# Node phase behind layer 1 of a four-layer graph network: feature sums on ScalarE, the table's bias by TensorE with a copy by ScalarE, three groups interleaved on VectorE

## Chip, cores, metric

One core of one Trainium2 chip. The metric is the device time of one execution in microseconds (us), the median over the runs; lower is better.

## What is computed

A graph network of four layers over 12,500 nodes with 128 features and 200,000 edges, all in float32. Ahead of each layer stands a normalisation without learned factors, followed by a relu; each layer adds its result to `x`. The changed stretch is the end of layer 1 (a sum over edges that ends in a relu) and the beginning of layer 2:

```python
def _layernorm(x, axis=-1, eps=1e-05):
    m = jnp.mean(x, axis=axis, keepdims=True)
    v = jnp.var(x, axis=axis, keepdims=True)
    return (x - m) / jnp.sqrt(v + eps)
...
x = x + _L1_gnn_ref(h, edge_index, edge_attr_64, ...)   # relu(segment_sum(h[col] @ W_lin + ... , row))
h = jnp.maximum(_layernorm(x, axis=-1), 0.0)
x = x + _L2_gnn_ref(h, edge_index, edge_weight, ...)    # needs h[src] @ pw + pb for every edge; returns h + ...
```

So for every node this stretch needs: the relu of its edge sum added to `x`; the normalised, rectified `h`; `h` added back to `x` (layer 2 returns `h +` its result); and a table `h @ pw + pb`, from which layer 2 gathers a row for each edge.

## The kernel before

The program is a row of phases with a barrier of all engines behind each: a front phase, an edge phase for layer 0, a seam fix, `node_phase(0, 1)`, a scatter phase for layer 1, `node_phase(1, 2)`, and so on. Only `node_phase(post=1, pre=2)` is changed in what it does. `post` is the layer that ends in it, `pre` the one that it prepares.

**Tiling.** Nodes are padded to 128 x 98: 128 partitions with NT = 98 nodes each. They are worked in NG = 14 groups of GT = 7 nodes a partition, so a tile `N3` is 128 x 7 x 128 floats, 896 columns a partition, 448 KB. `k.X` holds `x` in on-chip memory throughout.

**Engines and order.** Each engine runs its own instruction stream in program order; semaphores tie them. `ch.link` issues an instruction and waits for its end; `ch.step` only counts it. In this phase, for each group g:

1. SyncE's queue (SP): `load(g)` brings seven tiles `part` from the seven partial sums `by_src` in DRAM (`SUMS` = 7, L658), into one of two buffers, once `rows_used` says that group g-2 has read it. `store(g)` writes the finished table tile (L670), once `tab_ready` says that it is there. The program order of the queue is load 0, load 1, then in each turn g: load(g+2), store(g). A wait in that queue holds all that stands behind it.
2. VectorE, `finish(g)`: sums the seven parts (L767 over three pairs at once, L768, L769, L772) and adds the relu to X (L773). `norm(g)`: `center` sums X over features (L782), makes the mean (L783), subtracts it (L784); `deviation` waits for ScalarE's squares, sums them (L789), forms variance + eps (L790), waits for ScalarE's root; then the reciprocal (L801), `h` (L804) and X + h (L809). Then `table(g-1)`: the matmul result plus the bias `pb`, from PSUM (L816).
3. ScalarE: `square(g)`, the Square over the tile (L874) and the Sqrt (L876); `transposed(g)`, the copy of the transposed `h` out of PSUM (L880).
4. TensorE: seven transposes of `h` (L959) into `psA`, then, once `hT` is copied, seven matmuls with `pw` (L965) into one of two `psC`.

So VectorE's order is finish(0), norm(0), finish(1), norm(1), table(0), finish(2), norm(2), table(1), ... and table(13) at the end. `cen`, `v7`, `r7`, `hT` exist once; `h`, `tab`, `psC` and `part` twice.

Of the kernel before, what the change touches and what calls it, by code (L numbers as in the profile page):

```python
# [17 lines left out]
P = 128  # L18
HEADS, HDIM = 4, 32
D = HEADS * HDIM  # L20
JC = 28
BUFS = 4
GT = 7
SUMS = 7
BIG = 1.0e38
EPS = 1e-5
# [39 lines left out]
def bc_mid(ap, n):  # L66

    return ap.unsqueeze(1).to_broadcast([ap.shape[0], n, ap.shape[1]])
# [514 lines left out]
def node_phase(nc, k, a, post, pre):  # L583
# [10 lines left out]
    with Phase(nc, f"n{post}{pre}") as ph:  # L594
# [17 lines left out]
        if post == 1:  # L612
            part = [ph.sb(f"part{q}", [P, SUMS, GT, D]) for q in range(2)]
            y2 = ph.sb("y2", N3)
            part_in = [ph.sem(f"part_in{q}") for q in range(2)]
        if post == 2:
            aT, uT = ph.sb("aT", [P, GT * P]), ph.sb("uT", [P, GT * P])
# [26 lines left out]
        @block.sync  # L644
        def _(sp):
            ph.give_credits(sp)

            def load(g):
                q = g % 2
                if post == 0:  # L650
                    if g >= 2:
                        sp.wait_ge(fsn_used, g - 1)
                    sp.dma_start(fsn[q][:, :, :], nodes(k.tab0s)[:, group(g), 0:D]).then_inc(fsn_in[q], 16)
                if post == 1:
                    if g >= 2:
                        sp.wait_ge(rows_used, g - 1)
                    for t in range(SUMS):
                        sp.dma_start(part[q][:, t, :, :], nodes(k.by_src[t][0:P * NT, :])[:, group(g), :]).then_inc(part_in[q], 16)  # L658

            def store(g):  # L660
                q = g % 2
                if pre is None:
                    sp.wait_ge(x_done, g + 1)
                    sp.dma_start(nodes(a["out"])[:, group(g), :], k.X[:, group(g), :]).then_inc(x_out, 16)
                else:
                    sp.wait_ge(tab_ready, g + 1)
                if pre == 1:
                    sp.dma_start(nodes(k.tab1)[:, group(g), :], tab[q][:, :, :]).then_inc(tab_out[q], 16)
                elif pre == 2:
                    sp.dma_start(nodes(k.tab2)[:, group(g), :], tab[q][:, :, :]).then_inc(tab_out[q], 16)  # L670
                elif pre == 3:
                    sp.dma_start(nodes(k.tab3)[:, group(g), :], tab[q][:, :, 0:132]).then_inc(tab_out[q], 16)
                    sp.dma_start(nodes(k.ar_tab)[:, group(g), :], tab[q][:, :, 132:136]).then_inc(tab_out[q], 16)

            load(0)
            load(1)
            for g in range(NG):
                if g + 2 < NG:
                    load(g + 2)
                store(g)  # L680
            if pre is None:
                sp.wait_ge(x_out, NG * 16)
            else:
                for q in range(2):
                    sp.wait_ge(tab_out[q], NG // 2 * 16 * stores)
# [33 lines left out]
        def _(v):  # L719
# [26 lines left out]
            def finish(g):  # L746
                xg, q = k.X[:, group(g), :], g % 2
                if post == 0:
                    r, e = rg[g % AHEAD], ex[q]
                    v.wait_ge(ex_done, g + 1)  # L750
                    ch.link(v.tensor_tensor(den[:, :].rearrange(th, h=HEADS), r[:, :, 128:132], e[:, 0, :].rearrange(th, h=HEADS), ALU.mult))
                    ch.link(v.tensor_tensor(den[:, :], den[:, :], e[:, 1, :], ALU.add))
                    ch.link(v.reciprocal(den[:, :], den[:, :]))
                    ch.link(v.tensor_tensor(e[:, :, :], e[:, :, :], bc_mid(den[:, :], 2), ALU.mult))
                    v.tensor_tensor(y[:, :, :].rearrange("p t (h c) -> p t h c", h=HEADS), r[:, :, 0:D].rearrange("p t (h c) -> p t h c", h=HEADS),
                                    bc_last(e[:, 0, :].rearrange(th, h=HEADS), HDIM), ALU.mult).then_inc(rows_used, 1)
                    v.wait_ge(fsn_in[q], (g // 2 + 1) * 16)
                    v.tensor_tensor(cen[:, :, :].rearrange(q4, h=HEADS), fsn[q][:, :, :].rearrange(q4, h=HEADS),
                                    bc_last(e[:, 1, :], HDIM), ALU.mult).then_inc(fsn_used, 1)
                    v.wait_ge(rows_used, g + 1)  # L760
                    v.wait_ge(fsn_used, g + 1)
                    ch.link(v.tensor_tensor(y[:, :, :], y[:, :, :], cen[:, :, :], ALU.add))
                    ch.link(v.scalar_tensor_tensor(out=xg, in0=y[:, :, :], scalar=0.0, in1=xg, op0=ALU.max, op1=ALU.add))
                elif post == 1:
                    pt = part[q]
                    v.wait_ge(part_in[q], (g // 2 + 1) * (16 * SUMS))
                    ch.link(v.tensor_tensor(pt[:, 0:3, :, :], pt[:, 0:3, :, :], pt[:, 3:6, :, :], ALU.add))  # L767
                    ch.step(v.tensor_tensor(y[:, :, :], pt[:, 0, :, :], pt[:, 1, :, :], ALU.add))  # L768
                    v.tensor_tensor(y2[:, :, :], pt[:, 2, :, :], pt[:, 6, :, :], ALU.add).then_inc(rows_used, 1)  # L769
                    v.wait_ge(dve_step, ch.base + ch.n)  # L770
                    v.wait_ge(rows_used, g + 1)
                    ch.link(v.tensor_tensor(y[:, :, :], y[:, :, :], y2[:, :, :], ALU.add))  # L772
                    ch.link(v.scalar_tensor_tensor(out=xg, in0=y[:, :, :], scalar=0.0, in1=xg, op0=ALU.max, op1=ALU.add))  # L773
                elif post == 2:
                    v.wait_ge(post_mm, g + 1)
                    v.tensor_tensor(y[:, :, :], psB[:, 0:GT * D].rearrange("p (t c) -> p t c", c=D), bc_mid(k.mb2[:, :], GT), ALU.add).then_inc(post_used, 1)
                    v.wait_ge(post_used, g + 1)
                    ch.link(v.tensor_tensor(xg, y[:, :, :], xg, ALU.add))
# [14 lines left out]
            def norm(g):  # L793
                xg, q = k.X[:, group(g), :], g % 2
                center(xg)
                if post == 2:

                    v.wait_ge(cen_ready, g + 1)
                    ch.step(v.tensor_tensor(xg, xg, bc_mid(k.lnb[:, :], GT), ALU.add))
                deviation(g)  # L800
                ch.link(v.reciprocal(r7[:, :], v7[:, :]))  # L801
                if g >= 2:
                    v.wait_ge(hT_ps, g - 1)
                v.scalar_tensor_tensor(out=h[q][:, :, :], in0=cen[:, :, :], scalar=0.0, in1=bc_last(r7[:, :], D),  # L804
                                       op0=ALU.max, op1=ALU.mult).then_inc(h_ready, 1)
                if pre == 2:

                    v.wait_ge(h_ready, g + 1)
                    ch.link(v.tensor_tensor(xg, xg, h[q][:, :, :], ALU.add))  # L809

            def table(g):

                v.wait_ge(tab_ps, g + 1)
                if g >= 2:
                    v.wait_ge(tab_out[g % 2], g // 2 * 16)
                v.tensor_tensor(tab[g % 2][:, :, :], psC[g % 2][:, 0:GT * D].rearrange("p (t c) -> p t c", c=D),  # L816
                                bc_mid(k.pb[:, :], GT), ALU.add).then_inc(tab_ready, 1)

            if post == 3:
                def deviate(g):  # L820
# [28 lines left out]
            for g in range(NG):  # L849
                finish(g)  # L850
                if post == 0 and g + 1 < NG:
                    weigh(g + 1)
                norm(g)
                if pre == 2 and g >= 1:
                    table(g - 1)
            if pre == 2:
                table(NG - 1)

        @block.scalar
        def _(act):  # L860
# [21 lines left out]
            def table(g):  # L882

                q = g % 2
                act.wait_ge(tab_ps, g + 1)
                if g >= 2:
                    act.wait_ge(tab_out[q], g // 2 * 16 * stores)
                    act.wait_ge(sent[q], g // 2 * 16 * GT)
                pc = psC[g % NPC][:, 0:GT * ST].rearrange("p (t c) -> p t c", c=ST)[:, :, 0:NC]
                act.activation(tab[q][:, :, 0:NC], pc, ACT.Copy).then_inc(tab_ready, 1)  # L890

            if post == 3:
# [12 lines left out]
                    last.then_inc(scale_done, 1)  # L905
                return

            if post == 0:
                weights(0)
            if post == 2:  # L910
                mlp(0)
            for g in range(NG):
# [3 lines left out]
                    mlp(g + 1)  # L916
                square(g)
                transposed(g)
                if pre != 2:
                    table(g)  # L920

        @block.tensor
        def _(pe):
# [26 lines left out]
            for g in range(NG):  # L950
# [11 lines left out]
                if g >= NPC:  # L962
                    pe.wait_ge(tab_ready, g - NPC + 1)
                for t in range(GT):
                    last = pe.matmul(psC[g % NPC][:, t * ST:t * ST + NC], hT[:, t * P:(t + 1) * P], w[:, 0:NC], start=True, stop=True)  # L965
                last.then_inc(tab_ps, 1)


# [919 lines left out]
```

## Time and profile before

| | us |
|---|---|
| median of 3 runs | 10651.37 |
| lowest and highest | 10643.62, 10651.84 |
| the profiled execution, its time | 10641.63 |
| its span, first to last instruction | 10639.8 |
| the changed phase in it, first load to last copy | 5899.5 to 6137.4 |

All times are from the start of the span. The views name the engines PE (TensorE matmul), PEld (its weight load), DVE (VectorE), ACT (ScalarE), POOL (GpSimd) and SP (SyncE); SPq is SyncE's queue of transfers. A row of a timeline has start, duration, engine, line, operation, output<-inputs, shape, count, and in brackets how long the engine had been idle and what released it. A row by stretch has the stretch's length and then, for PE, PEld, DVE, ACT and POOL, the busy time and the number of instructions in brackets, then the granted TensorE clock, the DMA engines' share and GB/s. A row of waits has the total, the number of times, and the longest.

### The profile page before, as it was taken

To read this page: it belongs to the slowest core of one execution; us is meant where nothing else is said; L and a number is where in the kernel's file an instruction comes from. 1 tells how busy PE (TensorE), PEld (TensorE's weight loads), DVE (VectorE), ACT (ScalarE), POOL (GpSimd) and SP (SyncE) were. 2 spreads that over 40 slices of the span, in tenths; PEclk is the share of its full clock that TensorE was granted. 3 is DMA by queue.
4 is the path that set the end of the run, shared out by engine and by line. 5 is a ranking of instruction groups with operands and counts; after the bars stand their busy time and mean duration, and the time that the engine had idled before them with its cause. 6 is when DMAs were issued, how large, how long until landed. Compare 5 with 4: busy or idle time off the path is not lost. (4 is left out here: it accounts for less than half of the span.)

```text
span 10639.8 us, 100819 instructions
## 1 busy us (share of the span) xinstructions
PE 5418.5 (51%) x25947; PEld 4429.0 (42%) x25947; DVE 5824.5 (55%) x14705; ACT 2272.1 (21%) x4309; POOL 7721.2 (73%) x6982
## 2 busy tenths in 40 slices
PE   4246656564375555555552276666766433333330
PEld 3146656564264444444442243333433333333330
DVE  5258877776564444444442645555554345455555
ACT  2111111111243333333331123323332200000003
POOL 3477777775688888888888167777776677777775
PEclk7577777776555555555555556666566655555555
DMA  9645555553365555555554534334343244444442
GB/s 387 228 168 199 196 190 186 180 190 126 102 111 88 88 88 88 88 88 88 88 88 46 194 109 130 127 124 128 122 128 89 58 119 112 120 117 114 119 112 84
DMA packets 601543, 1385.98 MB, mean 130 GB/s; under 512 B 172405, under 2 KB 427690, under 8 KB 550002
## 3 DMA queue, kind: packets, MB, share of 16 engines
q0 software_dynamic: 401760, 471.84, 24.1%
q1 hardware_dynamic: 191418, 805.43, 21.3%
q10 hardware_dynamic: 8064, 105.98, 2.4%
q14 instruction: 268, 2.20, 0.1%
q8 instruction: 33, 0.54, 0.0%
HBM read 747.50 MB, written 635.23 MB: 130 GB/s over the span
## 5 line engine op out<-in xcount | busy, mean ns | idle before, releaser
L1151 POOL DMA_INDIRECT e_row<-tab,e_sidx x3136 | 2986.8, 952 | 1226.6 <-issue 955.2
L1499 POOL DMA_INDIRECT by_src<-e_sums,e_to x1568 | 2487.2, 1586 | 533.2 <-issue 404.0
L1151 POOL DMA_INDIRECT e_row<-tab0s,e_sidx x1568 | 1507.9, 962 | 479.0 <-issue 477.3
L1264 DVE SCALAR_TENSOR_TENSOR e_row<-e_row,e_kb 128x132 f32<-128x132 f32 (+1 forms) x4536 | 1622.1, 358 | 163.1
L1630 PE MATMUL e_sps<-e_f,e_same 128*128 128x128 f32 x3136 | 767.1, 426 | 1121.7 <-issue 1069.4
L1371 PE MATMUL e_scp<-wet,e_eft 16*128 16x4 f32 x3136 | 677.5, 349 | 1289.9 <-DMA e_eft<-in_edge_attr_T 1289.9
L1371 PEld LDWEIGHTS e_scp<-wet,e_eft 16*128 16x128 f32 x3136 | 672.8, 327 | 1294.8 <-issue 671.7
L1345 PE MATMUL e_eT<-ident,e_row 128*128 128x128 f32 x3136 | 707.7, 311 | 967.6 <-DMA e_row<-tab0s,e_sidx 616.5
L1630 PEld LDWEIGHTS e_sps<-e_f,e_same 128*128 128x128 f32 x3136 | 703.4, 329 | 1164.6 <-issue 1096.7
L986 DVE SCALAR_TENSOR_TENSOR e_f<-e_f,e_kb 128x132 f32<-128x132 f32 x3024 | 1079.9, 357 | 133.7 <-issue 25.3
L1345 PEld LDWEIGHTS e_eT<-ident,e_row 128*128 128x128 f32 x3136 | 546.7, 218 | 971.3 <-issue 912.7
L1542 DVE TENSOR_TENSOR e_dup<-e_same,before 128x512 f32<-128x512 f32 x392 | 269.8, 688 | 1174.5 <-ACT e_same L1582 1171.7
L1615 PE MATMUL e_vps<-we,e_attr 65*128 65x128 f32 x3136 | 803.5, 437 | 0.0
L1615 PEld LDWEIGHTS e_vps<-we,e_attr 65*128 65x128 f32 x3136 | 689.0, 323 | 169.0 <-issue 109.5
L1579 ACT ACTIVATE e_same<-e_bps,e_scol 128x128 f32<-128x128 f32 x1568 | 447.7, 369 | 1365.5 <-POOLq L1498 1116.7
L1398 PE MATMUL e_wps<-fw,e_u 128*128 128x128 f32 x3136 | 678.2, 383 | 0.0
L1346 PE MATMUL e_eT<-ident,e_f 128*128 128x128 f32 x3136 | 670.9, 299 | 0.0
L1398 PEld LDWEIGHTS e_wps<-fw,e_u 128*128 128x128 f32 x3136 | 580.0, 277 | 141.4 <-issue 141.4
L1381 PE MATMUL e_zps<-e_rbf,fw 51*128 51x512 f32 x784 | 556.6, 838 | 28.5 <-ACT e_rbf L1290 28.5
L1301 ACT ACTIVATE e_rT<-e_eT 128x512 f32<-128x512 f32 x392 | 234.1, 597 | 1461.1 <-PE e_eT L1346 1455.5
L1346 PEld LDWEIGHTS e_eT<-ident,e_f 128*128 128x128 f32 x3136 | 542.6, 217 | 0.0
L1304 ACT ACTIVATE e_wx<-e_df 128x112 f32<-128x112 f32 x112 | 30.0, 268 | 2322.3 <-DVE e_df L1235 2322.3
(303 smaller groups left out, 7694.4 us busy)
## 6 DMA issues: line engine op xcount, KB each, us to landing
rows<-e_row SPq DMA_DIRECT2D x112, 1904.0 KB
e_f<-spread SPq DMA_DIRECT2D x112, 1848.0 KB, 7.8
spread<-zero_rows ACTq DMA_DIRECT2D x56, 1848.0 KB
rows<-e_row SPq DMA_DIRECT2D x56, 1792.0 KB
e_attr<-in_edge_attr_T SPq DMA_DIRECT2D x56, 896.0 KB
e_row<-tab,e_sidx POOLq DMA_INDIRECT x3136, 2.6
by_src<-zero_rows SPq DMA_DIRECT2D x98, 480.0 KB
n_part<-by_src SPq DMA_DIRECT2D x98, 448.0 KB
```

What stands on the lines that cost most here:

```text
L986: self.ch.link(self.v.scalar_tensor_tensor(out=self.F[:, j, :], in0=prev, scalar=self.kb[:, j:j + 1], in1=self.F[:, j, :], op0=ALU.mult, o ...
L1151: pool.indirect_dma_start(R[q][:, j, 0:GC], None, table, bass.IndirectOffsetOnAxis(ap=sidx[q][:, j:j + 1], axis=0)).then_inc(rows_in[q], 16)
L1264: ch.link(v.scalar_tensor_tensor(out=rq[:, j, 0:SUM], in0=prev, scalar=kb[q][:, j:j + 1], in1=rq[:, j, 0:SUM], op0=ALU.mult, op1=ALU.add))
L1345: pe.matmul(o, R[q][:, 4 * b + j, 0:D], k.ident[:, :], start=True, stop=False)
L1346: mm = pe.matmul(o, F[z][:, 4 * b + j, 0:D], k.ident[:, :], start=False, stop=True)
L1371: mm = pe.matmul(scp[z][:, j * HEADS:(j + 1) * HEADS], eft[z][:, j * P:(j + 1) * P], k.wet[:, :], start=True, stop=True)
L1381: pe.matmul(ring(zps, q * NB + b), k.fw1[lo:lo + 51, :], rbf[q % 2][lo:lo + 51, at:at + 512], start=True, stop=True).then_inc(z_ready, 1)
L1398: mm = pe.matmul(ring(wps, q * NB + b, j), u[:, (4 * b + j) * P:(4 * b + j + 1) * P], k.fw2[:, :], start=False, stop=(j == 3))
L1499: pool.indirect_dma_start(k.by_src[j % SUMS], bass.IndirectOffsetOnAxis(ap=to[q][:, j:j + 1], axis=0), sums[q][:, j, :], None, compute_op= ...
L1579: a1 = act.activation(same[z][:, j, :], bps[z][:, j * P:(j + 1) * P], ACT.Square, bias=scol[:, 4 * b + j:4 * b + j + 1], scale=-1.0)
L1615: mm = pe.matmul(vps[z][:, j * P:(j + 1) * P], attr[w][0:65, (4 * b + j) * P:(4 * b + j + 1) * P], k.we[0:65, :], start=True, stop=True)
L1630: mm = pe.matmul(sps[z][:, j * D:(j + 1) * D], same[z][:, j, :], F[w][:, 4 * b + j, 0:D], start=True, stop=True)
```

## The change

Only the phase with `post == 1` (and `pre == 2`) gets new streams:

- VectorE has three functions in place of `finish`, `norm` and `table`: `total(g)` (the parts' sum and X), `centre(g)` (mean and subtraction; the sum comes from ScalarE) and `features(g)` (reciprocal, `h`, X + h). Their order is total(0), then in turn g: total(g+1), features(g-1), centre(g).
- ScalarE takes both sums over features, with a sum output on seven Copy activations of 128x128 (`mean`) and on seven Square ones (`variance`); Sqrt gets the factor 1/D and eps as a bias. It also takes the table out of PSUM (`table`), in turn g: mean(g+1), variance(g), table(g-2), transposed(g-1).
- TensorE adds the bias with a matmul of one contracted row behind each of the seven.
- The sync queue stores group g-1 in turn g, behind load(g+2).

```diff
@@ node_phase @@
         if post == 1:
             part = [ph.sb(f"part{q}", [P, SUMS, GT, D]) for q in range(2)]
             y2 = ph.sb("y2", N3)
+            xsum, xvar, eps = [ph.sb(f"xsum{q}", [P, GT]) for q in range(2)], ph.sb("xvar", [P, GT]), ph.sb("eps", [P, 1])
+            copied = ph.sb("copied", N3)
+            x_ready, xsum_ready = ph.sem("x_ready"), ph.sem("xsum_ready")
@@ sync @@
             for g in range(NG):
                 if g + 2 < NG:
                     load(g + 2)
-                store(g)
+                if post == 1 and g >= 1:
+                    store(g - 1)
+                elif post != 1:
+                    store(g)
+            if post == 1:
+                store(NG - 1)
@@ vector @@
+            if post == 1:
+                def total(g):
+
+                    xg, pt = k.X[:, group(g), :], part[g % 2]
+                    v.wait_ge(part_in[g % 2], (g // 2 + 1) * (16 * SUMS))
+                    ch.link(v.tensor_tensor(pt[:, 0:3, :, :], pt[:, 0:3, :, :], pt[:, 3:6, :, :], ALU.add))
+                    ch.step(v.tensor_tensor(y[:, :, :], pt[:, 0, :, :], pt[:, 1, :, :], ALU.add))
+                    v.tensor_tensor(y2[:, :, :], pt[:, 2, :, :], pt[:, 6, :, :], ALU.add).then_inc(rows_used, 1)
+                    v.wait_ge(dve_step, ch.base + ch.n)
+                    v.wait_ge(rows_used, g + 1)
+                    ch.link(v.tensor_tensor(y[:, :, :], y[:, :, :], y2[:, :, :], ALU.add))
+                    v.scalar_tensor_tensor(out=xg, in0=y[:, :, :], scalar=0.0, in1=xg, op0=ALU.max, op1=ALU.add).then_inc(x_ready, 1)
+
+                def centre(g):
+                    xg = k.X[:, group(g), :]
+                    v.wait_ge(xsum_ready, g + 1)
+                    ch.link(v.tensor_scalar(m7[:, :], xsum[g % 2][:, :], 1.0 / D, None, ALU.mult))
+                    v.tensor_tensor(cen[:, :, :], xg, bc_last(m7[:, :], D), ALU.subtract).then_inc(cen_ready, 1)
+
+                def features(g):
+                    xg, q = k.X[:, group(g), :], g % 2
+                    v.wait_ge(std_ready, g + 1)
+                    ch.link(v.reciprocal(r7[:, :], v7[:, :]))
+                    if g >= 2:
+                        v.wait_ge(hT_ps, g - 1)
+                    v.scalar_tensor_tensor(out=h[q][:, :, :], in0=cen[:, :, :], scalar=0.0, in1=bc_last(r7[:, :], D),
+                                           op0=ALU.max, op1=ALU.mult).then_inc(h_ready, 1)
                     v.wait_ge(h_ready, g + 1)
                     ch.link(v.tensor_tensor(xg, xg, h[q][:, :, :], ALU.add))
 
-            def table(g):
-
-                v.wait_ge(tab_ps, g + 1)
-                if g >= 2:
-                    v.wait_ge(tab_out[g % 2], g // 2 * 16)
-                v.tensor_tensor(tab[g % 2][:, :, :], psC[g % 2][:, 0:GT * D].rearrange("p (t c) -> p t c", c=D),
-                                bc_mid(k.pb[:, :], GT), ALU.add).then_inc(tab_ready, 1)
+                ch.step(v.memset(eps[:, :], EPS))
+                total(0)
+                for g in range(NG):
+                    if g + 1 < NG:
+                        total(g + 1)
+                    if g >= 1:
+                        features(g - 1)
+                    centre(g)
+                features(NG - 1)
+                return
@@ scalar @@
                 act.wait_ge(tab_ps, g + 1)
                 if g >= 2:
                     act.wait_ge(tab_out[q], g // 2 * 16 * stores)
-                    act.wait_ge(sent[q], g // 2 * 16 * GT)
+                    if SPREAD:
+                        act.wait_ge(sent[q], g // 2 * 16 * GT)
                 pc = psC[g % NPC][:, 0:GT * ST].rearrange("p (t c) -> p t c", c=ST)[:, :, 0:NC]
                 act.activation(tab[q][:, :, 0:NC], pc, ACT.Copy).then_inc(tab_ready, 1)
 
+            if post == 1:
+                def mean(g):
+                    act.wait_ge(x_ready, g + 1)
+                    if g >= 1:
+                        act.wait_ge(xsum_ready, g)
+                    for t in range(GT):
+                        last = act.activation(copied[:, t, :], k.X[:, g * GT + t, :], ACT.Copy, accum_out=xsum[g % 2][:, t:t + 1])
+                    last.then_inc(xsum_ready, 1)
+
+                def variance(g):
+                    act.wait_ge(cen_ready, g + 1)
+                    for t in range(GT):
+                        last = act.activation(sq[:, t, :], cen[:, t, :], ACT.Square, accum_out=xvar[:, t:t + 1])
+                    last.then_inc(sq_ready, 1)
+                    act.wait_ge(sq_ready, g + 1)
+                    act.activation(v7[:, :], xvar[:, :], ACT.Sqrt, bias=eps[:, 0:1], scale=1.0 / D).then_inc(std_ready, 1)
+
+                mean(0)
+                for g in range(NG):
+                    if g + 1 < NG:
+                        mean(g + 1)
+                    variance(g)
+                    if g >= 2:
+                        table(g - 2)
+                    if g >= 1:
+                        transposed(g - 1)
+                table(NG - 2)
+                transposed(NG - 1)
+                table(NG - 1)
                 return
@@ tensor @@
                 for t in range(GT):
-                    last = pe.matmul(psC[g % NPC][:, t * ST:t * ST + NC], hT[:, t * P:(t + 1) * P], w[:, 0:NC], start=True, stop=True)
+                    last = pe.matmul(psC[g % NPC][:, t * ST:t * ST + NC], hT[:, t * P:(t + 1) * P], w[:, 0:NC], start=True, stop=(pre != 2))
+                    if pre == 2:
+                        last = pe.matmul(psC[g % NPC][:, t * ST:t * ST + NC], k.ones[0:1, :], k.pb[0:1, :], start=False, stop=True)
                 last.then_inc(tab_ps, 1)
```

## Rows read from the trace of the kernel before

**Rows 1.** The page: busy time of each engine over the whole span.

```profile
PE 5418.5 (51%) x25947; PEld 4429.0 (42%) x25947; DVE 5824.5 (55%) x14705; ACT 2272.1 (21%) x4309; POOL 7721.2 (73%) x6982
```

**Rows 2.** Busy time by stretch: the node phase behind layer 1.

```profile
5900.00:6141.00 241.00, 71.22 (x294) 61.81 (x294) 199.33 (x197) 29.04 (x42) 0.00 (x0) 0.54 0.56 213
```

**Rows 3.** In order of time: the first loads and the first group.

```profile
5899.46 19.27 SPq L658 DMA_DIRECT2D n_part<-by_src  x21
5910.37 2.96 DVE L767 TENSOR_TENSOR n_part<-n_part 128x2688 f32<-128x2688 f32 x1 [203.35 <-DMA n_part<-by_src]
```

**Rows 4.** Groups by line, 5895 to 6150 us: busy us, mean ns, idle before.

```profile
L767 DVE TENSOR_TENSOR n_part<-n_part 128x2688 f32<-128x2688 f32 x14 | 41.3, 2949 | 203.4 <-DMA n_part<-by_src 203.3
...
L789 DVE TENSOR_REDUCE n_s<-n_sq 128x7 f32<-128x896 f32 x14 | 15.2, 1086 | 14.2 <-ACT n_sq L874 14.2
...
L874 ACT ACTIVATE n_sq<-n_cen 128x896 f32<-128x896 f32 x14 | 13.3, 949 | 332.6 <-DVE n_cen L784 332.6
L880 ACT ACTIVATE n_hT<-n_psA 128x896 f32<-128x896 f32 x14 | 12.8, 917 | 44.9 <-PE n_psA L959 44.9
...
L876 ACT ACTIVATE n_v<-n_v 128x7 f32<-128x7 f32 x14 | 2.9, 208 | 19.0 <-DVE n_v L790 19.0
```

**Rows 5.** In order of time, second group: start us, us, engine, line.

```profile
5924.20 1.75 PE L959 MATMUL n_psA<-ident,n_h 128*128 128x128 f32 x7 [217.45 <-DVE n_h L804]
5925.30 2.96 DVE L767 TENSOR_TENSOR n_part<-n_part 128x2688 f32<-128x2688 f32 x1
...
5926.96 3.35 PE L965 MATMUL n_psC<-pw,n_hT 128*128 128x128 f32 x14 [1.01 <-ACT n_hT L880]
...
5931.62 1.09 DVE L773 SCALAR_TENSOR_TENSOR X<-n_y,X 128x896 f32<-128x896 f32 x1
5932.74 1.09 DVE L782 TENSOR_REDUCE n_s<-X 128x7 f32<-128x896 f32 x1
...
5934.07 1.09 DVE L784 TENSOR_TENSOR n_cen<-X,n_m 128x896 f32<-128x896 f32 x1
...
5937.74 0.20 DVE L801 RECIPROCAL n_r<-n_v 128x7 f32<-128x7 f32 x1 [0.27 <-ACT n_v L876]
...
5940.23 1.09 DVE L816 TENSOR_TENSOR n_tab<-n_psC,pb 128x896 f32<-128x896 f32 x1
...
5941.24 2.95 DVE L767 TENSOR_TENSOR n_part<-n_part 128x2688 f32<-128x2688 f32 x1
5941.35 0.33 SPq L670 DMA_DIRECT2D tab<-n_tab  x1
5941.72 3.80 SPq L658 DMA_DIRECT2D n_part<-by_src  x7
```

**Rows 6.** Waits of the sync queue in the phase.

```profile
SPq L670 <- DVE n_tab L816: 171.5, 14, 22.6
SPq L658 <- DVE n_y L769: 8.6, 1, 8.6
```

**Rows 7.** Last phase, ScalarE's seven scaled tiles: in order of time, and by line.

```profile
10502.58 2.15 ACT L904 ACTIVATE n3None_scaled<-n3None_cen,n3None_r 128x128 f32<-128x128 f32 x7 [0.27 <-DVE n3None_r L822]
...
L904 ACT ACTIVATE n3None_scaled<-n3None_cen,n3None_r 128x128 f32<-128x128 f32 x98 | 30.1, 388 | 3.8 <-DVE n3None_r L822 3.8
```

**Rows 8.** DMA by stretch (last two columns: share, GB/s), and the loads' size.

```profile
5949.00:5950.00 1.00, 0.00 (x0) 0.00 (x0) 0.93 (x3) 0.00 (x0) 0.00 (x0) 0.50 1.01 409
...
5900.00:5925.30 25.30, 1.10 (x5) 1.10 (x6) 13.22 (x13) 1.16 (x2) 0.00 (x0) 0.50 0.99 380
5942.00:5952.00 10.00, 3.16 (x14) 2.94 (x14) 8.81 (x8) 0.88 (x1) 0.00 (x0) 0.67 0.98 365
...
n_part<-by_src SPq DMA_DIRECT2D x98, 448.0 KB
```

**Rows 9.** The end of the phase, in order of time.

```profile
6116.41 2.95 DVE L767 TENSOR_TENSOR n_part<-n_part 128x2688 f32<-128x2688 f32 x1
...
6136.32 1.09 DVE L816 TENSOR_TENSOR n_tab<-n_psC,pb 128x896 f32<-128x896 f32 x1 [3.91 <-PE n_psC L965]
```

More of the change, by code:

```diff
@@ L763, in finish @@
                     ch.link(v.scalar_tensor_tensor(out=xg, in0=y[:, :, :], scalar=0.0, in1=xg, op0=ALU.max, op1=ALU.add))
[L764 to L773, printed above, removed]
                 elif post == 2:
@@ L805, in norm @@
                                        op0=ALU.max, op1=ALU.mult).then_inc(h_ready, 1)
-                if pre == 2:
+            if post == 1:
[22 more added lines that the diff above has]
+                                           op0=ALU.max, op1=ALU.mult).then_inc(h_ready, 1)
@@ L853, in _ @@
                 norm(g)
[L854 to L857, printed above, removed]
         @block.scalar
@@ L906, in _ @@
                 return
+            if post == 1:
[25 more added lines that the diff above has]
+                table(NG - 1)
+                return
             if post == 0:
@@ L918, in _ @@
                 transposed(g)
-                if pre != 2:
-                    table(g)
+                table(g)
         @block.tensor
```

## The prediction, made before the changed kernel ran

> **What bounds the kernel now.** I read the page first, then the stretch of the changed phase, its groups by line, one group of nodes in order of time, the waits of the sync queue, and the DMA share by stretch. The page shows no engine full over the whole span [rows 1], so the stretch of the change is read by itself. The node phase behind layer 1 runs from the first load, 5899.5 us, to the end of the last biased copy, 6136.32 + 1.09 = 6137.4 us: 238 of 10639.8 us [rows 3, 9]. In it VectorE is busy 199 us and ScalarE 29 [rows 2]. VectorE is the bound: after one wait of 203 us (the phase before it, and the first load) it waits for a load never again [rows 4]. One group of 7 x 128 nodes, from one L767 to the next, takes 5941.24 - 5925.30 = 15.94 us [rows 5]; the 13 intervals from 5910.37 to 6116.41 give 15.85 [rows 3, 9]. In each VectorE loses 1.0 us to ScalarE's Square (14.2 us over 14, ahead of L789) and 0.27 us to its Sqrt [rows 4, 5]. The loads are hidden: the sync queue's waits are 171.5 us for the biased copies and 8.6 us once for a freed buffer, and VectorE finds its parts landed [rows 4, 6].
>
> **What VectorE loses.** Gone per group: the sum L782 (1.12 us with its handover), the sum L789 with the wait ahead of it, L790 and the wait for Sqrt (from the end of L784's own 1.09 us at 5935.16 to L801 at 5937.74, 2.58 us), and the biased copy L816 (1.01) [rows 5]. Differences of starts in [rows 5] give what stays. From L767 to L773 (L768, L769 and L772 between) 6.3 us, and L773 about 1.0 now that its follower doesn't wait for it: 7.3 for `total`. From L801 through L804 and L809 to L816, 2.5 for `features`. From L782 to L784 1.33, of it 1.12 L782's, so 0.2 for L783, and L784's 1.1: 1.3 for `centre`. That is 11.1 us of VectorE per group and a gain of 4.8 us, 68 us over 14 groups, if nothing else ends later.
>
> **What ScalarE gets.** Two runs of seven 128x128 activations with a sum output, Sqrt, the copy of hT and the copy of the table. The last three have rows: 0.21, 0.92 and, for the same shape, 0.92 us [rows 4]; I take 0.25, 0.95 and 0.95 with their handovers. No row shows a sum output. The nearest is L904 in the last phase, also 128x128 over seven tiles but with no sum: 2.15 us for seven and 0.39 for one, so they overlap by 0.09 [rows 7]. L904 reads its scale from a tile, which Copy and Square here don't: Square takes 0.949 us for 896 columns and Sqrt 0.208 for 7 [rows 4], so 0.83 ns a column, and 128 columns 0.31. Less the overlap, the lower bound is 0.22. From above, if each sum is fetched by a small instruction of its own, the price is 0.39 + 0.21, that of the 128x7 Sqrt: 0.60. I take 0.43, just above the middle, for the sum must be written somehow, so 3.0 us for seven and 3.25 for `variance` with Sqrt. ScalarE's load is then 3.0 + 3.25 + 1.9 = 8.2 us per group (at 0.60, 10.6), still below 11.1; ScalarE is not the bound by its load.
>
> The rows also say what the swap is worth by itself: VectorE summed 896 columns in 1.12 us, ScalarE will want seven turns of 0.43. The Trainium skill (ScalarE: Activation LUTs, Rules for kernel authors) says to leave adds and multiplies to VectorE. By that rule the sums would stay where they were; in the chain below `variance` would then be 0.95 + 1.12 + 0.2 + 0.5 = 2.8 us and not 3.25, some 5 us less over ten turns, which is no result of its own. It also says (VectorE: DVE Perf Modes, Two Vector instructions with no wait between them) that an op which writes out its accumulator is two instructions, there for VectorE; no row here shows either engine's.
>
> **What TensorE gets.** Seven matmuls of one contracted row per group. Now the 14 records of one group take 3.35 us, and the seven transposes 1.75 [rows 5]. The added ones cost between nothing and as much again; I take as much again, 6.7 us in all, since the nearest rows are matmuls with the same 128x128 output. In steady state this is hidden, since the copy that reads them comes an iteration later. At the end it is not.
>
> **What moves: the store, and behind it the load.** This decides. The sync queue is in order. Before, load(j+3) stands behind store(j), which waits for L816 of group j; VectorE did that ahead of `finish`(j+2), so the load had a whole group's time: issued from 5941.72, landed by about 5952, when 3.65 of its and the store's 3.67 MB have moved in 10.0 us, and first needed one group after 5941.2, at 5957.2 [rows 5, 8]. Now the queue's order is L2, L3, S0, L4, S1, L5: load(j+4) stands behind store(j). And `table`(j), which the store waits for, has moved to ScalarE, in iteration j+2, behind `variance`(j+2), which waits for `centre`(j+2). On VectorE the instruction right behind `centre`(j+2) is `total`(j+4) (iteration j+3), which waits for load(j+4). So VectorE asks for a load whose issue must still wait for work that VectorE's previous step has just released. The buffer (two of them) has been free since `total`(j+2), but the queue stands at the store. Everything of VectorE's is queued behind that wait: `features`(j+2), `centre`(j+3), and through them ScalarE and TensorE. It hits `total`(4) to `total`(13), ten times.
>
> The cycle from one `total` to the next is then serial:
> - VectorE: `total` 7.3, `features` 2.5, `centre` 1.3 = 11.1 us. ScalarE's sums of X (3.0) run beside the 3.8 us of the latter two.
> - ScalarE: `variance` 3.25 and `table` 0.95 = 4.2 us.
> - The store and seven loads, 8 x 448 KB = 3.67 MB: 10.0 us for 3.65 MB from 5942.0, 0.65 from the store's issue at 5941.35 to that, 0.1 to the last byte and its signal: 10.8 us [rows 5, 8]. It holds here unchanged, since the same eight transfers go in the same order. The very first load took 10.9 us from issue to use, with another behind it [rows 3].
>
> Sum 26.1 us, against 15.85 before: 10.3 us more for each of the nine intervals between `total`(4) and `total`(13).
>
> **The whole phase.** `total`(0) starts at 5910.4 as before. Loads 0 to 2 run back to back until 5925.3 [rows 8], 14 of the 448 KB transfers at their 380 GB/s take 16.9 us from 5900.4, so `total`(1) starts at about 5917.8, as load 1 lands; with `centre`(0) it ends at 5926.4. `total`(2) and `total`(3) take an 11.1 us iteration each: 5948.6. Then the first stall, 4.2 + 10.8: `total`(4) at 5963.6. Nine intervals of 26.1: `total`(13) at 6198.5. The tail: 11.1 (`total`(13), `features`(11), `centre`(12)), 3.25 + 1.9 on ScalarE until hT(11) is copied, then TensorE's in-order chain of 6.7 (tables 11), 1.8 (transposes), 0.95 (copy), 6.7, 1.8, 0.95, 6.7, 0.95: 43 us in all, where before the last L767 (6116.4) stood 21 us ahead of the end [rows 9]. The end is at 6241.3 against 6137.4: 104 us later. The profiled execution took 10641.63 us, so 10745.5; the median of the runs shown is 9.7 us above that execution, so I state 10755 us, 1.0% slower.
>
> **Bounds.** Sum outputs at 0.22: ten cycles of 1.5 us less, -15; at 0.60: 1.2 us more in `variance`, and the sums of X (4.2) outlast their 3.8 us of cover by 0.4 to 0.7, so +18. The transfer: at 409 GB/s, its best stretch [rows 8], 9.0 us plus 0.9 of latency, -9; with the loads arriving at 340 GB/s plus that latency, 11.7, +9, and reads and writes mixing differently, up to +15. Extra matmuls at nothing: three times 3.35 in the tail, -9. They won't all fall on one side: about -24 to +32 together, so the likeliest case's own range is 10731 to 10787.
>
> **Rivals.**
> - The loads don't stall VectorE (other side). The place is the sync queue. Were load(j+4) on its way before `centre`(j+2), the phase would run at 11.1 us per group: `total`(4) at 5948.6, `total`(13) at 5948.6 + 9 x 11.1 = 6048.5, the end at about 6091, 46 us earlier: 10605. It would need 3.67 MB per 11.1 us, 331 GB/s, under the 365 that the rows show [rows 8]. It decides where the exposed time per group falls under 15.9 - 11.1 = 4.8 us, and ScalarE's 4.2 us alone nearly fill that. For it: VectorE never waits for a load behind the first, and the buffers are free in time. Against it: the order in both queues. 5%.
> - ScalarE's sums are dear, around 1 us each: then `variance` is 7.25 and the sums of X outlast their cover by 3.2 us; the period becomes 33.3 us and the time about 10845. Nothing among rows is near 1 us for 128 columns. 4%.
> - The stall is there but shorter than I make it (only part of a load is waited for, below the bounds): 10655 to 10731. 6%.
> - The transfer is much slower or each handover longer, past 10787: 8%.
> - The change does not interleave at all, and gains and losses cancel within 0.2% (21 us), which is about what a measurement of this kernel can tell from no change: 1%.
>
> That leaves 76% for the forecast. The range 10729 to 10789 takes in its bounds and the edges of two neighbours. By the cases: slower 0.93, same 0.02, faster 0.05.
>
> **What the profile after would show.** L767's successor on VectorE waits for the DMA of the parts ten times, 15 us each, about 150 us in all; starts of `total` 26 us apart from the fifth on, 11 us apart for the two before it. In the sync queue the wait in front of the store stays, and the loads' issue follows each table copy within 1 us. DMA is idle between loads, some 60% of the time. VectorE's busy time falls by about 14 x 3.4 = 48 us, ScalarE's rises by over 70. The seven sums show 1.6 to 4.2 us. I am wrong if `total` starts every 11 us (the queue is not held), or if the stretch between table copy and the next `total` is far from 10.8 us.

## The result, and the profile after

The changed kernel takes 10755.05 us (median; 10751.77 to 10757.69) against 10648.73 us for the kernel before beside it: a ratio of 1.0101, 95% interval 1.0089 to 1.0113, 106 us slower. Its profiled execution has a span of 10750.0 us, 110.2 us more than before.

The same stretch, from the first load to the last copy, the answer to [rows 2] and [rows 3]:

```profile
5900.00:6252.00 352.00, 167.13 (x490) 116.80 (x490) 151.04 (x141) 87.03 (x434) 0.00 (x0) 0.50 0.38 145
```

```profile
5902.65 6.98 SPq L661 DMA_DIRECT2D n_part<-by_src  x14
...
5913.34 2.96 DVE L810 TENSOR_TENSOR n_part<-n_part 128x2688 f32<-128x2688 f32 x1 [10.54 <-DMA n_part<-by_src]
...
5921.23 2.96 DVE L810 TENSOR_TENSOR n_part<-n_part 128x2688 f32<-128x2688 f32 x1 [0.48 <-DMA n_part<-by_src]
```

VectorE is busy for 48 us less than before and ScalarE for 58 us more, in a stretch that is 112 us longer: first `total` to the end of the last copy is 5913.34 to 6252.72, 339.4 us, against 5910.37 to 6137.41, 227.0 us. The 3.0 us by which it starts later are left out of the account. They lie in what runs ahead of the phase and vary from execution to execution: in the runs below the first sum starts anywhere from 5907.2 to 5911.6. Outside the stretch the span is 10410.6 us against 10412.8. The whole difference lies in the phase.

By line, the answer to [rows 4] (L810 stands where L767 stood; busy us, mean ns | idle ahead):

```profile
L1019 PE MATMUL n_psC<-pw,n_hT 128*128 128x128 f32 x196 | 77.9, 502 | 55.3 <-ACT n_hT L903 55.3
L1021 PE MATMUL n_psC<-pb,ones 1*128 1x128 f32 x196 | 77.6, 497 | 0.0
...
L810 DVE TENSOR_TENSOR n_part<-n_part 128x2688 f32<-128x2688 f32 x14 | 41.4, 2957 | 159.8 <-DMA n_part<-by_src 159.8
L938 ACT ACTIVATE n_copied<-X 128x128 f32<-128x128 f32 x98 | 28.9, 296 | 404.1 <-DVE X L816 404.1
L944 ACT ACTIVATE n_sq<-n_cen 128x128 f32<-128x128 f32 x98 | 28.8, 295 | 20.7 <-DVE n_cen L822 20.7
...
L938 ACT ACTIVATION_READ_ACCUMULATOR n_copied<-X 128x1 f32 x98 | 18.3, 187 | 0.0
...
L914 ACT ACTIVATE n_tab<-n_psC 128x896 f32<-128x896 f32 x14 | 12.6, 902 | 26.2 <-PE n_psC L1021 26.1
```

L810 sat idle 160 us for DMA; 11.0 of them are loads 0 and 1, the rest ten waits of 14.9 us. Before, the first was the only one; its 203 us are no rival to the 160, since nearly all of it is the phase ahead, and now the memset of `eps` at 5902.7 ends that idle time. Each sum output is an instruction of its own (READ_ACCUMULATOR).

One stalled cycle in order of time, the answer to [rows 5]; it is read from one L810 to the next:

```profile
5966.62 2.96 DVE L810 TENSOR_TENSOR n_part<-n_part 128x2688 f32<-128x2688 f32 x1 [14.75 <-DMA n_part<-by_src]
...
5972.94 1.09 DVE L816 SCALAR_TENSOR_TENSOR X<-n_y,X 128x896 f32<-128x896 f32 x1
...
5976.63 1.09 DVE L822 TENSOR_TENSOR n_cen<-X,n_m 128x896 f32<-128x896 f32 x1
5977.76 0.31 ACT L944 ACTIVATE n_sq<-n_cen 128x128 f32<-128x128 f32 x1 [1.54 <-DVE n_cen L822]
...
5980.15 0.90 ACT L914 ACTIVATE n_tab<-n_psC 128x896 f32<-128x896 f32 x1
...
5981.07 0.33 SPq L673 DMA_DIRECT2D tab<-n_tab  x1
5981.44 3.65 SPq L661 DMA_DIRECT2D n_part<-by_src  x7
...
5992.35 2.96 DVE L810 TENSOR_TENSOR n_part<-n_part 128x2688 f32<-128x2688 f32 x1 [14.62 <-DMA n_part<-by_src]
```

VectorE: 5966.62 to the end of L822 at 5977.72, 11.1 us. Then ScalarE's squares, root and table copy until the store at 5981.07, 3.35 us. Then store and seven loads, and L810 11.28 us after the store's issue. On this chain nothing overlaps; TensorE's tables run beside the transfer, off it. The sync queue's waits up to 6245, the answer to [rows 6], and DMA in that cycle, to [rows 8]:

```profile
SPq L673 <- ACT n_tab L914: 268.4, 13, 25.8
...
SPq L661 <- DVE n_y L812: 13.4, 2, 8.8
```

```profile
5982.00:5992.00 10.00, 10.00 (x28) 6.89 (x28) 0.00 (x0) 0.00 (x0) 0.00 (x0) 0.50 0.95 362
5991.00:5992.00 1.00, 1.00 (x4) 0.58 (x3) 0.00 (x0) 0.00 (x0) 0.00 (x0) 0.50 0.47 190
```

The queue stands 268 us at 13 of its 14 stores; with the last, behind 6245, it is 281.0, against 171.5 for 14 before. It stands 13.4 us at a buffer, twice, at loads 2 and 3. The DMA engines work as fast as before (362 GB/s against 365) and then stop: their share over the stretch is 0.38.

The end of the phase, the answer to [rows 9]: the last `total`, one group's tables alternating between a full matmul and a one-row one, and the last copy.

```profile
6200.51 2.96 DVE L810 TENSOR_TENSOR n_part<-n_part 128x2688 f32<-128x2688 f32 x1 [14.64 <-DMA n_part<-by_src]
...
6228.68 0.79 PE L1019 MATMUL n_psC<-pw,n_hT 128*128 128x128 f32 x2 [1.01 <-ACT n_hT L903]
...
6229.40 0.79 PE L1021 MATMUL n_psC<-pb,ones 1*128 1x128 f32 x2
...
6230.13 0.80 PE L1019 MATMUL n_psC<-pw,n_hT 128*128 128x128 f32 x2
...
6251.80 0.92 ACT L914 ACTIVATE n_tab<-n_psC 128x896 f32<-128x896 f32 x1 [10.28 <-PE n_psC L1021]
```

A matmul (two records) starts every 0.72 us, so the group's 14 take 10.1 us, where seven took 3.35. The tail from the last `total` is 52.2 us, against 21.0.

### The profile page after: what moved, and what is told of

It reads as the page before. It is cut to its first block and busy times, and to the rows that moved or that the text cites. A ratio compares the mean times of both kernels' runs of the same rounds, so it can differ in the third digit from the quotient of the medians.

```text
span 10750.0 us, 101572 instructions
## 1 busy us (share of the span) xinstructions
PE 5629.0 (52%) x26143; PEld 4543.2 (42%) x26143; DVE 5774.3 (54%) x14650; ACT 2330.1 (22%) x4701; POOL 7717.6 (72%) x6982
## 5 line engine op out<-in xcount | busy, mean ns | idle before, releaser
L1454 PE MATMUL e_wps<-fw,e_u 128*128 128x128 f32 x3136 | 722.4, 402 | 0.0
L1454 PEld LDWEIGHTS e_wps<-fw,e_u 128*128 128x128 f32 x3136 | 618.6, 293 | 150.3 <-issue 150.3
L1437 PE MATMUL e_zps<-e_rbf,fw 51*128 51x512 f32 x784 | 613.7, 916 | 28.3 <-ACT e_rbf L1346 28.3
## 6 DMA issues: line engine op xcount, KB each, us to landing
e_attr<-in_edge_attr_T SPq DMA_DIRECT2D x56, 896.0 KB, 11.3
```

What stands on the lines that cost most here:

```text
L1437: pe.matmul(ring(zps, q * NB + b), k.fw1[lo:lo + 51, :], rbf[q % 2][lo:lo + 51, at:at + 512], start=True, stop=True).then_inc(z_ready, 1)
L1454: mm = pe.matmul(ring(wps, q * NB + b, j), u[:, (4 * b + j) * P:(4 * b + j + 1) * P], k.fw2[:, :], start=False, stop=(j == 3))
```

## The experiments

Ratios are to the kernel before, run on the same chip. Its median there was 10635.9 to 10642.9 us in the experiments, against 10648.7 beside the changed kernel, so compare rows by their ratios and not by their times. Cycle is the mean distance of starts of the parts' sum from group 4 to group 13; tail is from the last such start to the end of the last table copy; phase is from the first start to that end. All from each run's own trace.

| kernel | us | ratio, 95% interval | cycle | tail | phase |
|---|---|---|---|---|---|
| before | 10648.7 | | 15.92 | 21.0 | 227.0 |
| changed | 10755.1 | 1.0101, 1.0089 to 1.0113 | 25.99 | 52.2 | 339.4 |
| three_buffers_same_order | 10748.8 | 1.0107, 1.0090 to 1.0123 | 25.97 | 52.2 | 339.6 |
| store_two_later | 10620.5 | 0.9986, 0.9976 to 0.9995 | 13.46 | 52.3 | 211.9 |
| store_three_later | 10624.7 | 0.9982, 0.9973 to 0.9992 | 11.67 | 66.1 | 209.5 |
| table_ahead | 10711.2 | 1.0070, 1.0053 to 1.0087 | 22.01 | 52.9 | 304.3 |
| four_of_seven_parts | 10714.9 | 1.0074, 1.0057 to 1.0090 | 22.73 | 52.2 | 306.9 |
| copy_alone | 10633.7 | 0.9992, 0.9982 to 1.0002 | 14.93 | 27.8 | 221.9 |
| sums_alone | 10650.7 | 1.0015, 1.0005 to 1.0024 | 16.97 | 22.1 | 241.7 |
| bias_wide | 10744.9 | 1.0095, 1.0078 to 1.0112 | 26.13 | 42.9 | 331.2 |
| bias_grouped | 10742.3 | 1.0099, 1.0079 to 1.0119 | 25.90 | 42.9 | 329.6 |
| bias_left_out | 10732.4 | 1.0090, 1.0070 to 1.0110 | 26.00 | 29.6 | 316.7 |
| three_later_bias_wide | 10593.7 | 0.9955, 0.9938 to 0.9971 | 11.01 | 42.9 | 180.4 |

**Is it the buffer or the queue?** Three buffers with the order of the queue untouched:

```diff
-                    if g >= 2:
-                        sp.wait_ge(rows_used, g - 1)
+                    if g >= 3:
+                        sp.wait_ge(rows_used, g - 2)
...
-                        sp.dma_start(part[q][:, t, :, :], nodes(k.by_src[t][0:P * NT, :])[:, group(g), :]).then_inc(part_in[q], 16)
+                        sp.dma_start(part[g % 3][:, t, :, :], nodes(k.by_src[t][0:P * NT, :])[:, group(g), :]).then_inc(part_in[g % 3], 16)
... # total(g) reads part[g % 3] in the same way
```

> The changed kernel with three part buffers instead of two and the sync queue's order of loads and stores untouched. Theory (the place in the queue): nothing changes, 10755 within 5 us, ten waits of 15 us as before. Rival (the load waits for a buffer to come free): the waits go and the time falls to about 10640.

```profile
L810 DVE TENSOR_TENSOR n_part<-n_part 128x2688 f32<-128x2688 f32 x14 | 41.4, 2957 | 160.2 <-DMA n_part<-by_src 160.2
```

The wait is 160.2 us again. A free buffer changes nothing, so it is not what the load waited for. (Moving the stores the other way, back to turn g as in the kernel before, would lock up with ScalarE's new order, as far as the code says: load(j+3) would wait for `table`(j), that for `centre`(j+2), and that for `total`(j+3), which waits for load(j+3). It wasn't tried.)

**The stores later in the queue**, by one turn, and (store_three_later, with 3 for 2) by two:

```diff
-                if post == 1 and g >= 1:
-                    store(g - 1)
+                if post == 1 and g >= 2:
+                    store(g - 2)
... # the stores left over follow the loop
```

> The changed kernel with each store one turn later in the sync queue, so that load(j+5), no longer load(j+4), stands behind store(j). Theory (the queue holds the load): VectorE's waits for the parts go from 160 us to under 15, and the phase becomes bound by TensorE's in-order chain of 10.1 us tables, 1.75 transposes and 0.95 copy, 12.9 us per group; the time falls by about 119 us to 10636. Rival (the transfers themselves, or ScalarE's sums, set the 26 us): no fall by more than 30 us, 10725 or more.

> The changed kernel with each store two turns later in the sync queue: load(j+6) stands behind store(j). Theory: the same as one turn later, since TensorE's 12.9 us per group is then the bound: about 10636. If the load one turn later is still late, this one is faster than that by up to 15 us.

Store_two_later, the same line:

```profile
L811 DVE TENSOR_TENSOR n_part<-n_part 128x2688 f32<-128x2688 f32 x14 | 41.4, 2957 | 33.2 <-DMA n_part<-by_src 33.2
```

The wait falls from 160 to 33 us and the time by 1.15% of the kernel before. Of the 33 us, 12.0 are loads 0 and 1; 21 us are left over nine waits, where 149 us over ten were. The expectation of under 15 us was missed, and that of 12.9 us per group too: the distances from group 4 on still go from 11.5 to 16.0 us, 13.46 on the mean. The second turn takes most of that away (cycle 11.67, and 4.8 us of waits, all in the last four groups). But the time stays: 0.9982 against 0.9986, with intervals that overlap. What bounds now shows in the table copies of the last three groups of store_three_later:

```profile
6094.44 0.92 ACT L915 ACTIVATE n_tab<-n_psC 128x896 f32<-128x896 f32 x1 [7.92 <-PE n_psC L1022]
...
6107.33 0.92 ACT L915 ACTIVATE n_tab<-n_psC 128x896 f32<-128x896 f32 x1 [10.29 <-PE n_psC L1022]
...
6120.21 0.92 ACT L915 ACTIVATE n_tab<-n_psC 128x896 f32<-128x896 f32 x1 [10.29 <-PE n_psC L1022]
```

They are 12.9 us apart, each after a wait for TensorE: 10.1 of tables, 1.75 of transposes and ScalarE's copy in between. VectorE runs ahead and the backlog comes out as a tail of 66.1 us.

**The terms of the stalled cycle.** ScalarE's part, moved ahead of the wait for `centre`; and the transfer, with three of seven parts loaded for groups 0 and 1 only (the later groups add stale tiles, so part of the sums is left out):

```diff
+                    if g >= 2:
+                        table(g - 2)
                     variance(g)
-                    if g >= 2:
-                        table(g - 2)
```

```diff
-                    for t in range(SUMS):
+                    for t in (range(SUMS) if g < 2 else (0, 1, 2, 6)):
... # VectorE waits for as many transfers as there are
```

> The changed kernel with ScalarE's table(g-2) ahead of variance(g), behind mean(g+1), so the store and the load behind it no longer wait for centre(g) and the squares. Theory: the table is ready 3.0 us behind X (2.05 of sums, 0.95 of copy) where centre ends 3.8 us behind X, so about 3.5 to 4 us come off each of ten cycles: 10755 - 37 = 10718. Rival (the length of the transfer alone matters, ScalarE's place does not): no change.

> The changed kernel, but from group 2 on only four of the seven partial sums are loaded (the other three tiles keep what groups 0 and 1 brought), every instruction of the engines as it was; this leaves out part of the sums. Theory (the transfer is exposed in full in each cycle): five transfers of 448 KB in place of eight, 1.38 MB less at about 380 GB/s, 3.6 us off each of ten cycles; 10755 - 35 = 10720. Rival (a fixed wait, or a partly hidden transfer): less than 10 us.

```profile
5988.94 1.09 DVE L816 SCALAR_TENSOR_TENSOR X<-n_y,X 128x896 f32<-128x896 f32 x1
...
5992.13 0.89 ACT L914 ACTIVATE n_tab<-n_psC 128x896 f32<-128x896 f32 x1
...
5992.64 1.09 DVE L822 TENSOR_TENSOR n_cen<-X,n_m 128x896 f32<-128x896 f32 x1
5993.05 0.33 SPq L673 DMA_DIRECT2D tab<-n_tab  x1
...
6004.34 2.96 DVE L810 TENSOR_TENSOR n_part<-n_part 128x2688 f32<-128x2688 f32 x1 [10.61 <-DMA n_part<-by_src]
```

In table_ahead the store goes 0.7 us before `centre` ends (5992.64 + 1.09), not 3.35 behind it: 4.0 us off the cycle. The transfer is as long as ever, 5993.05 to 6004.34, 11.29 us. Four_of_seven_parts:

```profile
L810 DVE TENSOR_TENSOR n_part<-n_part 128x2688 f32<-128x2688 f32 x14 | 41.4, 2957 | 128.0 <-DMA n_part<-by_src 128.0
```

32 us less of waiting, 3.3 us per cycle for 1.38 MB less: exposed in full, at 420 GB/s for the bytes left out.

**One part of the change alone**, each in the kernel before, with its queue order and no interleaving:

```diff
 # copy_alone, ScalarE; TensorE adds the bias as in the change, VectorE's table() is gone
                 square(g)
+                if pre == 2 and g >= 1:
+                    table(g - 1)
                 transposed(g)
...
```

```diff
 # sums_alone, VectorE in this phase; ScalarE does the seven Copy and seven Square activations of the change ahead of Sqrt
-                center(xg)
+                v.wait_ge(xsum_ready, g + 1)
+                ch.link(v.tensor_scalar(m7[:, :], xsum[:, :], 1.0 / D, None, ALU.mult))
+                v.tensor_tensor(cen[:, :, :], xg, bc_last(m7[:, :], D), ALU.subtract).then_inc(cen_ready, 1)
+                v.wait_ge(std_ready, g + 1)
-                deviation(g)
```

> The kernel before with one part of the change: bias by TensorE, copy by ScalarE (behind the squares of the next group), VectorE otherwise as before and no interleaving, the sync queue as before. Theory: VectorE loses 1.0 us per group, 14 us, and the tail gains 7 to 9 us by the longer tables; 10643, within 0.2% of before; no wait for loads. Rival (the bias on TensorE by itself costs the 100 us): 10700 or more.

> The kernel before with the feature sums alone moved to ScalarE, not interleaved; table and bias stay on VectorE, the sync queue as before. Theory: VectorE now waits for seven sums of X (about 2.2 us with handovers, in place of 1.12) and for seven squares and Sqrt (about 2.5 in place of 2.58): 1.0 us more per group, 14 us, a ratio to before of 1.0013. Rival (ScalarE's sums are what makes the changed kernel slow): a ratio of 1.005 or more.

```profile
L811 DVE RECIPROCAL n_r<-n_v 128x7 f32<-128x7 f32 x14 | 2.8, 200 | 35.7 <-ACT n_v L895 35.7
L800 DVE TENSOR_SCALAR n_m<-n_xsum 128x7 f32<-128x7 f32 x14 | 2.4, 172 | 31.1 <-ACT n_copied L888 31.1
```

The copy alone gains 1.0 us per group and gives 6.8 back in the tail. The sums alone cost 1.05 us per group: VectorE waits 2.2 us ahead of the mean, where its own sum took 1.12, and 2.55 ahead of the reciprocal, where that stretch took 2.58. Neither comes near 1%. The third part, the interleaving with its new order of the engines' steps, wasn't run by itself; that the slow-down needs it together with the queue's order is inferred from these two and from the runs with later stores.

**TensorE's tables.** Two wide one-row matmuls per group; the same fourteen with the one-row ones first in each bank; and none (the bias is left out):

```diff
 # bias_grouped; bias_wide has one matmul of 512 and one of 384 columns for the first inner loop
+                    for lo, hi in ((0, 4), (4, GT)):
+                        for t in range(lo, hi):
+                            pe.matmul(psC[...], k.ones[0:1, :], k.pb[0:1, :], start=(t == lo), stop=False)
+                        for t in range(lo, hi):
+                            last = pe.matmul(psC[...], hT[:, t * P:(t + 1) * P], w[:, 0:NC], start=False, stop=(t == hi - 1))
```

> The changed kernel with the bias in two wide matmuls of one contracted row (512 and 384 columns), each opening its bank, in place of seven of 128 columns between the others. Theory (the tables' 10.1 us show only in the tail of three groups, since in the stalled stretch TensorE waits anyway): a group's tables fall to 6 to 7 us, the tail by 9 to 12 us, the time to about 10745, the stalled cycles stay at 26 us. Rival (TensorE shares the cycle): over 30 us less.

> The changed kernel with the same fourteen matmuls of a group in another order: per bank the one-row bias matmuls first, then the full ones, no longer in turn. If the alternation is what stretches each matmul from 0.48 to 0.72 us, the group's tables fall from 10.1 us to 6.5 to 7.5; if a one-row matmul costs as such, they stay at 10.1. Time about 1 us above to 10 us below the changed kernel.

> The changed kernel without the seven bias matmuls (the bias is left out). The tables take 3.35 us again, the tail of the last three groups is 3 x 6.7 = 20 us shorter, the stalled cycles stay at 26 us: a ratio to before of about 1.008.

Bias_grouped, the last group's tables (two records a matmul):

```profile
6228.58 2.07 PE L1021 MATMUL n_psC<-pb,ones 1*128 1x128 f32 x8 [1.01 <-ACT n_hT L903]
6230.58 2.08 PE L1023 MATMUL n_psC<-pw,n_hT 128*128 128x128 f32 x8
6232.59 1.65 PE L1021 MATMUL n_psC<-pb,ones 1*128 1x128 f32 x6
6234.16 1.65 PE L1023 MATMUL n_psC<-pw,n_hT 128*128 128x128 f32 x6
```

From 6228.58 to 6235.81 is 7.2 us for the same fourteen matmuls: 0.50 to 0.52 us each in groups of one kind, 0.72 in turn, at a granted clock of 0.50 in both. (The grouped order also opens and closes each bank once, with the flags `start` and `stop`, and not once for each pair; no run tells the two apart. That a one-row matmul adds to what the full one just wrote is no sufficient reason: the full one behind it, which goes to other columns, starts 0.72 us later too.) The bias costs 3.9 us of TensorE per group when grouped or wide, 6.8 when alternated. In bias_wide the one-row matmul of 512 columns takes as long as four of 128:

```profile
6234.28 2.07 PE L1020 MATMUL n_psC<-pb,ones 1*128 1x512 f32 x2 [1.01 <-ACT n_hT L903]
```

In all three runs the cycle stays at 26 us; only the tail moves, by 9.3, 9.3 and 22.6 us. The last is more than 3 x 6.7 because in bias_left_out the granted clock was 1.00 (2.4 GHz) in the last stretch: the last group's tables took 1.83 us and not 3.35, and the transposes ahead of them 1.08 and not 1.75:

```profile
6225.50:6227.50 2.00, 1.83 (x14) 1.64 (x14) 0.00 (x0) 0.09 (x1) 0.00 (x0) 1.00 0.54 219
```

**Queue and tables together:** store_three_later and bias_wide in one kernel.

> Both: each store two turns later, and the bias in two wide matmuls. Theory: with the queue free and TensorE's tables at 6 to 7 us, VectorE's own 11.1 us per group is the bound; the phase falls below that of the kernel before: 10755 - 119 - 23 - 11, about 10602, 0.4% faster than before. If the DMA can't bring 3.67 MB in 11.1 us, 10615 to 10630.

```profile
L811 DVE TENSOR_TENSOR n_part<-n_part 128x2688 f32<-128x2688 f32 x14 | 41.3, 2952 | 12.8 <-DMA n_part<-by_src 12.8
...
5960.00:6048.00 88.00, 68.39 (x209) 44.24 (x208) 85.53 (x81) 49.81 (x248) 0.00 (x0) 0.54 0.84 317
```

Its last sum of the parts, and its last table copy:

```profile
6048.54 2.95 DVE L811 TENSOR_TENSOR n_part<-n_part 128x2688 f32<-128x2688 f32 x1
...
6090.54 0.92 ACT L915 ACTIVATE n_tab<-n_psC 128x896 f32<-128x896 f32 x1 [7.32 <-PE n_psC L1023]
```

VectorE is busy 85.5 of 88 us, waits for no load but the first two, and the cycle is 11.01 us, its own work. The DMA engines deliver 317 GB/s in it. At 0.9955 (0.9938 to 0.9971) it beats both kernels: the change is worth 0.45%, once its queue and its bias are mended.

## Why the prediction was right, and which of its terms were not

- **The mechanism held.** Load(j+4) behind store(j), ten exposed loads: ten waits of 14.9 us (forecast 15.0), one more turn of delay cuts them from 149 us to 21, a second to 4.8, and one more buffer does nothing.
- **VectorE's work** of 11.1 us per iteration: 11.1 in the trace, and 11.01 as the cycle when nothing else binds. Up to `total`(4) 53.3 us, forecast 53.2.
- **ScalarE's 4.2 us** was 3.35: a sum output costs 0.29 us, not 0.43. The fetch is an instruction of 0.19 us, but ACTIVATE and fetch overlap; I had added them for the upper end. The Trainium skill (VectorE: DVE Perf Modes, Two Vector instructions with no wait between them) says of VectorE that an op which also writes out its accumulator is two instructions. The trace shows the same of ScalarE, 98 ACTIVATE and 98 READ_ACCUMULATOR at L938.
- **The transfer's 10.8 us** was 11.3 to 12.6, 11.5 on the mean (25.99 - 14.45). In the cycle shown, stretches of 0.1 us have the last bytes move at about 5991.8, 10.7 us behind the store's issue and as forecast, and VectorE started at 5992.35: I gave the last byte and its signal 0.1 us, where it was some 0.55. In the longest cycle most was there by 6069.5, also 10.8 us behind the issue, but a share of 0.09 to 0.07, about one engine of the 16, went on to 6070.5 and beyond, and VectorE started at 6071.29. The two errors, 0.85 too much for ScalarE and 0.7 too little for the transfer, cancel: cycle 25.99, forecast 26.1, nine intervals 233.9 us, forecast 234.9.
- **TensorE's tables**, 6.7 us in the sum, were 10.1. That is the mis-sized term: three in the tail, 10 us, and the tail was 52.2 us against 42.8. I had priced the one-row matmuls at 3.35 us, as seven more of the same kind, and bounded them by nothing and that; they cost 6.8 us, outside the bound. That the two kinds in turn take 0.72 us each, and not 0.50, stood in no row of before. (The bound itself was added wrongly: three times 3.35 is 10, not 9.) As they were hidden elsewhere, it cost 9 us only, which the stated range has room for; in the mended queue it would have been the bound (store_three_later), which none of my rivals named.
- **The total.** The phase grew by 112.3 us, forecast 104. The medians differ by 106. That 10755 was met to the microsecond is luck: the phase came out 8.4 us longer than forecast, against 2.2 us less outside it, 3.9 us between the profiled executions' difference and the medians', and a median of before that is 2.6 us lower than the one I started from.
- **Busy times.** VectorE -48, as forecast; ScalarE +58, where I said over 70, from the same sums priced too high. DMA was idle 62% of the stretch (its share was 0.38), where I said some 60.
- **The rivals.** The other-sided one, a queue that doesn't hold, is what three_later_bias_wide makes true: the last L811 at 6048.5, the end at 6090.54 + 0.92 = 6091.5, as worked out for it (6048.5, 6091). It is not what the change does. The sums on ScalarE by themselves made the kernel slower, 1.0015 in sums_alone, where VectorE waits for them; interleaved and with the queue mended they cost VectorE no time, as its cycle is its own work, 11.01 us. The Trainium skill (ScalarE: Activation LUTs, Rules for kernel authors) says to use VectorE for adds and multiplies. Sums_alone agrees. In three_later_bias_wide, where VectorE is the bound, its two sums of 1.09 us each would lengthen the cycle of 11.01 us; that is an estimate from [rows 4] and [rows 5], and wasn't run.

## What to carry to other kernels

In an in-order queue that carries both loads and stores, ask of each load which store stands ahead of it, which instruction that store waits for, and how far the consumer of the load is by then; when an engine's steps are reordered, that distance changes even where the queue's code looks more relaxed. More buffers don't help a load that stands behind a store (1.0107 of the kernel before with three, 1.0101 with two). After freeing one bound, price the next engine's chain, here TensorE's 12.9 us.

## What the runs showed of the hardware

- Full and one-row matmuls in turn (f32, 128 columns, granted clock 0.50, 1.2 GHz): 0.72 us each; the same ones grouped by kind, with their bank opened and closed once: 0.50 to 0.52 each. A one-row matmul is no cheaper than a full one (four of either take 2.07 us), and one of 512 columns takes as long as four of 128, 2.07 us: bias_wide has the same tail as bias_grouped, 42.9 us.
- An activation of 128 columns with a sum output: ACTIVATE 0.296 us and READ_ACCUMULATOR 0.187, 0.29 us from one to the next.
